# Shared experts of a mixture-of-experts layer: the rows of a tile are normalised at the end of the tile two ahead, not at the head of the one ahead

## The chip, the cores and the metric

The kernel runs on one core of a Trainium2 chip. The metric is the device time in microseconds (us), the median of three executions. A profile of one more execution gives the span, the granted TensorE clock and every instruction with its start and length. PE is TensorE (PEld its weight loads), DVE is VectorE, ACT is ScalarE, POOL is GpSimd, SP is SyncE.

## The reference, cut to what matters

The program is two layers of cross attention and mixture of experts on 32 tiles of 128 tokens with 256 features. The change touches the shared expert of the second layer:

```python
mu = jnp.mean(xf, axis=-1, keepdims=True)
var = jnp.var(xf, axis=-1, keepdims=True)
xn = (xf - mu) * jax.lax.rsqrt(var + LN_EPS) * ln_scale + ln_bias
...                       # router: softmax, top 2, weights w
out = _swiglu(xf, sWg, sWu, sWd)
for e in range(NUM_EXPERTS):
    out = out + w[:, e:e + 1] * _swiglu(xf, Wg[e], Wu[e], Wd[e])
```

where `_swiglu(x, wg, wu, wd)` is `silu(x @ wg) * (x @ wu) @ wd`, with 256 inputs and 512 hidden features, and `xf` is itself the normalised input of the layer (each layer is called as `x + ffn(layernorm(x))`). So the kernel normalises each tile of `X` once, and the result serves the shared expert, and is scattered to the slots of the routed experts.

## The kernel before

The stage is `experts(..., routed=False)`. It runs over n = 32 tiles. Each engine has its own list of work, written out by hand, and `over_shared` (quoted with the functions below) unrolls tiles 0 to 3, loops over tiles 4 to 23 and 24 to 29 in turns of two, and unrolls the rest. Engines meet only through semaphores.

For each tile, **DVE** writes the normalised rows into `f1s_xin` (two TENSOR_SCALAR of 128x256, one for each of the two copies that go to the routed slots, and a small one of 128x4 with the weights: `slot_rows`, lines L1325 and L1327). The last of the three raises `x_ready`, for which two engines wait: **PE** transposes `f1s_xin` (L1413), and **POOL** issues two indirect DMAs that scatter the rows to `slots_in` (L1316). `f1s_xin` has two buffers, by the parity p of the tile. `normalise(i, p)` therefore waits until PE has transposed tile i-2 (`xt_done`) and both scatters of tile i-2 have landed (`sent[p]`).

Numbers are held as a sum of a high and a low part: ACT writes the high part of a transposed tile (`f1s_xT_high`, `f1s_hT_high`), DVE the low part (`rest`, L56: `f1s_xT_low`, `f1s_hT_low`), and each product is three passes on PE, of which the third is the one that reads the low part (L1431). In iteration i the engines do:

- PE: gate product of tile i; transpose of the hidden rows of tile i-1 (L1455); transpose of the input rows of tile i+1 (L1413); up product of tile i; down product of tile i-1
- ACT: silu of tile i; high part of the hidden rows of i-1; high part of the input rows of i+1
- DVE: normalise tile i+1; low part of the hidden rows of i-1; low part of the input rows of i+1; `hid` = up times silu of tile i (L1565); result `f1s_y` of tile i-1 (L1583), which waits for the down product

While this stage runs, the weights of the routed experts are split too. DVE computes low parts of 128x1024 pieces (`low<-raw,high` and `low_down<-raw_down,high_down`, L56), called by `low(...)` at these places: one at the end of each turn of two tiles in the first loop (10 in all), one at the end of each tile in the second loop (6), one after tile 30's iteration, and the remaining seven when all tiles are done.

Of the kernel before, what the change touches and what calls it, by code (L numbers as in the profile page):

```python
# [31 lines left out]
def wait(eng, sem, value):  # L32

    if isinstance(value, int) and value <= 0:
        return
    eng.wait_ge(sem, value)  # L36


def over_tiles(eng, n, body, extra=1):


    first, turns = 4, n // 2 - 1
    for i in range(first):
        body(i, i % 2)
    with eng.Fori(first // 2, turns) as turn:  # L45
        for p in (0, 1):
            body(2 * turn + p, p)
    for i in range(2 * turns, n + extra):
        body(i, i % 2)


def rest(dve, out, whole, high):

    return dve.tensor_tensor(out, whole, high.bitcast(F32), ALU.subtract)  # L56


def within(i, low, high):

    return not isinstance(i, int) or low <= i < high
# [1260 lines left out]
def slot_rows(dve, core, moe, st, dst, t):  # L1322

    for which in range(2):
        dve.tensor_scalar(dst[:, which, 0:D], core.X[:, t, :], st["norm"][:, t, 0:1], st["norm"][:, t, 2:3],  # L1325
                          ALU.subtract, ALU.mult)
    return dve.tensor_scalar(dst[:, :, D:ROW], st["meta"][:, t, :, :], 1.0, None, ALU.mult)  # L1327


def experts(core, io, moe, st, routed):  # L1330
# [3 lines left out]
    n = moe.tiles if routed else moe.nt  # L1334
    N = f"f{moe.layer}{'r' if routed else 's'}_"
    X, ident = core.X, core.ident
    with ExitStack() as ctx:
# [18 lines left out]
        def ring(p, u):  # L1356

            return u if U == 2 else p
# [18 lines left out]
        @block.sync  # L1377
        def _(sp):
            def load(i, p):
                wait(sp, xt_done, i - 1)  # L1380
                sp.dma_start(xin[:, p, 0, :], st["xs"][bass.ds(i * P, P), 0:D]).then_inc(x_in[p], 16)

            def keep(i, p):
                sp.wait_ge(y_ready, i + 1)
                sp.dma_start(core.rows_of(moe.layer)[i], y[:, p, :]).then_inc(kept[p], 16)

            def body(i, p):
                if routed and not gathers and within(i, 0, n):
                    load(i, p)
                if routed and not gathers and isinstance(i, int) and i == 1:  # L1390
                    sp.dma_start(meta[:], st["xs"][:, D:ROW].rearrange("(s p) m -> p s m", p=P)).then_inc(meta_loaded, 16)
                if not routed and within(i, 0, n):
                    keep(i, p)
            over_tiles(sp, n, body)
            if not routed:
                for p in range(2):
                    sp.wait_ge(kept[p], 8 * n)
# [147 lines left out]
        @block.vector  # L1545
        def _(dve):
            def normalise(i, p):
                wait(dve, xt_done, i - 1)
                wait(dve, sent[p], 16 * (i - p))
                slot_rows(dve, core, moe, st, xin[:, p], i).then_inc(x_ready, 1)  # L1550

            def xt(i, p):
                dve.wait_ge(xt_high, i + 1)
                rest(dve, xT[1][:, p, :], XTb[:, 0:D], xT[0][:, p, :]).then_inc(xt_split, 1)

            def ht(i, p, u):
                k, r = i * U + u, ring(p, u)
                dve.wait_ge(ht_high, k + 1)
                rest(dve, hT[1][:], HTb[r][:], hT[0][:]).then_inc(ht_split, 1)

            def multiply(i, p, u):
                k, r = i * U + u, ring(p, u)
                dve.wait_ge(silu_done, k + 1)
                dve.wait_ge(u_done, k + 1)
                dve.tensor_tensor(hid[:], Ub[r][:], sg[:, r, :], ALU.mult).then_inc(hid_ready, 1)  # L1565

            def places():

                dve.wait_ge(meta_loaded, 16)
                dve.scalar_tensor_tensor(out=place[:], in0=meta[:, :, 1], scalar=0.0,  # L1570
                                         in1=st["spare"][:].broadcast_to([P, n]), op0=ALU.is_equal, op1=ALU.mult)
                dve.drain()
                dve.tensor_tensor(place[:], place[:], meta[:, :, 1], ALU.add)
                dve.drain()
                dve.tensor_scalar(place[:], place[:], -1.0, None, ALU.add)
                dve.drain()

            def result(i, p):

                dve.wait_ge(d_done, (i + 1) * U)  # L1580
                if not routed:
                    wait(dve, kept[p], 8 * (i - p))
                    dve.tensor_tensor(y[:, p, :], Yb[:, 0:D], X[:, i, :], ALU.add).then_inc(y_ready, 1)  # L1583
                    return
                wait(dve, added[p], 8 * (i - p))
                dve.tensor_scalar(y[:, p, :], Yb[:, 0:D], gate_of[:, bass.ds(i, 1)], None, ALU.mult)  # L1586
                dve.tensor_copy(index[:, p:p + 1], place[:, bass.ds(i, 1)]).then_inc(y_ready, 1)  # L1587

            def next_index(i, p):

                wait(dve, x_in[p], 8 * (i - p))
                dve.tensor_copy(from_index[:, p:p + 1], place[:, bass.ds(i, 1)]).then_inc(index_ready, 1)

            if not routed:
                normalise(0, 0)
            if gathers:
                next_index(0, 0)
                next_index(1, 1)
            xt(0, 0)

            def body(i, p):
                if not routed and within(i, 0, n - 1):
                    normalise(i + 1, 1 - p)
                if gathers and within(i, 0, n - 2):
                    next_index(i + 2, p)
                for u in range(U):
                    if u == 0:
                        if within(i, 1, n + 1):
                            ht(i - 1, 1 - p, U - 1)
                        if within(i, 0, n - 1):  # L1610
                            xt(i + 1, 1 - p)
                    elif within(i, 0, n):
                        ht(i, p, u - 1)
                    if within(i, 0, n):
                        multiply(i, p, u)
                    if u == 0 and within(i, 1, n + 1):
                        if routed and not gathers and isinstance(i, int) and i == 1:
                            places()
                        result(i - 1, 1 - p)

            def low(down, k, sem, count):

                high, low, raw = core.pieces(down)(k)
                dve.wait_ge(sem, count)
                rest(dve, low, raw, high)

            if routed:
                over_tiles(dve, n, body)
            else:
                over_shared(dve, n, body, lambda k: low(False, k, core.high_ready[1], 10),  # L1630
                            lambda k: low(True, k, last_high, k + 1))
                for k in range(10, 16):
                    low(False, k, last_high, k - 2)
                low(True, 7, last_high, 14)
# [41 lines left out]
def over_shared(eng, n, body, gate_up, down):  # L1676

    for i in range(4):
        body(i, i % 2)
    with eng.Fori(2, 12) as turn:  # L1680
        for p in (0, 1):
            body(2 * turn + p, p)
        gate_up(turn - 2)
    with eng.Fori(12, n // 2 - 1) as turn:
        for p in (0, 1):
            body(2 * turn + p, p)
            down(2 * turn + p - 24)
    for i in range(n - 2, n + 1):
        body(i, i % 2)
        if i == n - 2:  # L1690
            down(6)
# [84 lines left out]
```

## Time and profile before

| | us |
|---|---|
| median of three executions | 2097.14 |
| lowest and highest | 2094.9, 2097.69 |
| the profiled execution, own time | 2102.69 |
| its span | 2101.0 |
| mean granted TensorE clock | 0.945 |
| the shared experts, from the first normalised tile to the last result | 1546.27 to 1724.0 |

The profiled execution was 5.55 us longer than the median. A share of busy time says how much of the span an engine had an instruction in work; what an instruction waited for stands in brackets at the end of its row in the timeline.

### The profile page before, as it was taken

To read this page: it belongs to the slowest core of one execution; us is meant where nothing else is said; L and a number is where in the kernel's file an instruction comes from. 1 tells how busy PE (TensorE), PEld (TensorE's weight loads), DVE (VectorE), ACT (ScalarE), POOL (GpSimd) and SP (SyncE) were. 2 spreads that over 40 slices of the span, in tenths; PEclk is the share of its full clock that TensorE was granted. 3 is DMA by queue.
4 is the path that set the end of the run, shared out by engine and by line. 5 is a ranking of instruction groups with operands and counts; after the bars stand their busy time and mean duration, and the time that the engine had idled before them with its cause. 6 is when DMAs were issued, how large, how long until landed. Compare 5 with 4: busy or idle time off the path is not lost. (4 is left out here: it accounts for less than half of the span.)

```text
span 2101.0 us, 49216 instructions
## 1 busy us (share of the span) xinstructions
PE 1860.2 (89%) x14556; PEld 1577.0 (75%) x14557; DVE 1187.5 (57%) x2863; ACT 837.1 (40%) x1757; POOL 757.0 (36%) x1292
## 2 busy tenths in 40 slices
PE   5999995739999999999985899999559979999997
PEld 4888884638888888888874677777447767888886
DVE  4787885963333333333335788888566674444443
ACT  3766675512222222222223666666432242222222
POOL 4877773013333232323221232332233322333333
PEclk9999998569999999999997999999779999999999
DMA  6511110201111111111114711111112213333332
GB/s 217 182 45 37 45 38 27 81 13 29 27 28 27 27 27 27 27 27 27 27 21 138 240 63 53 60 63 54 46 41 73 73 55 53 52 55 54 51 55 38
DMA packets 116454, 122.09 MB, mean 58 GB/s; under 512 B 21568, under 2 KB 105536, under 8 KB 116384
## 3 DMA queue, kind: packets, MB, share of 16 engines
q1 hardware_dynamic: 90224, 85.85, 13.0%
q0 software_dynamic: 26160, 35.34, 10.2%
q8 instruction: 40, 0.66, 0.1%
q14 instruction: 30, 0.25, 0.0%
HBM read 64.12 MB, written 48.63 MB: 54 GB/s over the span
## 5 line engine op out<-in xcount | busy, mean ns | idle before, releaser
L56 DVE TENSOR_TENSOR f0r_hT_low<-bank,f0r_hT_high 128x512 fp32r<-128x512 f32 x134 | 92.7, 691 | 335.5 <-ACT f0r_hT_high L1514 335.5
L1504 ACT ACTIVATE f0r_sg<-bank 128x512 f32<-128x512 f32 x134 | 80.0, 597 | 473.1 <-PE bank L1431 473.1
L723 ACT COPY a_weightsT<-bank 128x512 f32<-128x512 f32 x256 | 148.1, 592 | 110.5 <-PE bank L889 107.5
L1431 PE MATMUL bank<-high,f0r_xT_high 128*128 x536 | 180.6, 418 | 8.2 <-issue 7.4
L1431 PE MATMUL bank<-low,f0r_xT_high 128*128 x536 | 167.7, 394 | 0.0
L1431 PE MATMUL bank<-high,f0r_xT_low 128*128 x536 | 166.9, 392 | 0.0
L718 ACT ACTIVATE a_scores<-a_scores 128x512 f32<-128x512 f32 x256 | 160.9, 641 | 9.9 <-POOL a_scores L384 9.7
L889 PE MATMUL bank<-ident,a_scores 128*128 128x128 f32 x1024 | 155.4, 280 | 0.7 <-ACT a_kT L707 0.4
L384 POOL TENSOR_TENSOR a_scores<-a_scores,a_mx 128x512 f32<-128x512 f32 x128 | 131.7, 1039 | 46.6 <-DVE a_mx L505 46.6
L1504 ACT ACTIVATE f1r_sg<-bank 128x512 f32<-128x512 f32 x71 | 42.5, 599 | 251.2 <-PE bank L1431 251.2
L889 PEld LDWEIGHTS bank<-ident,a_scores 128*128 128x128 f32 x1024 | 116.3, 144 | 24.0 <-issue 20.4
L1657 POOL TENSOR_TENSOR f0r_turn_taken<-eps 128x1 f32<-128x1 f32 x67 | 12.8, 191 | 336.2 <-DVE f0r_index L1587 331.9
L901 PE MATMUL bank<-a_weightsT,a_vsb 128*32 128x128 f32 x2048 | 103.4, 283 | 25.1 <-ACT a_weightsT L723 12.9
L56 DVE TENSOR_TENSOR f1r_hT_low<-bank,f1r_hT_high 128x512 fp32r<-128x512 f32 x71 | 49.1, 692 | 132.6 <-ACT f1r_hT_high L1514 132.6
L1658 POOL DMA_INDIRECT out<-f1r_y,f1r_index x71 | 111.2, 1567 | 34.3 <-issue 17.8
L1658 POOL DMA_INDIRECT sums<-f0r_y,f0r_index x67 | 106.5, 1590 | 35.9 <-issue 35.6
L1431 PEld LDWEIGHTS bank<-low,f0r_xT_high 128*128 128x128 f32 x536 | 101.2, 189 | 23.0
L1431 PEld LDWEIGHTS bank<-high,f0r_xT_low 128*128 128x128 f32 x536 | 100.8, 188 | 23.3
L1316 POOL DMA_INDIRECT slots_in<-f1s_xin,m_slot x64 | 61.6, 962 | 125.9 <-DVE f1s_xin L1327 115.8
L1431 PE MATMUL bank<-high,f1r_xT_high 128*128 x284 | 96.4, 420 | 6.1 <-issue 5.2
L1565 DVE TENSOR_TENSOR f0r_hid<-bank,f0r_sg 128x512 f32<-128x512 f32 x134 | 92.1, 687 | 7.4 <-PE bank L1431 1.1
L397 POOL TENSOR_TENSOR a_nvar<-a_nmv,eps 128x1 f32<-128x1 f32 x64 | 12.1, 189 | 230.5 <-DVE a_nmv L545 230.5
(275 smaller groups left out, 4761.7 us busy)
## 6 DMA issues: line engine op xcount, KB each, us to landing
f1r_xin<-slots_in SPq DMA_DIRECT2D x71, 128.0 KB, 2.1
slots_in<-a_zeros SPq DMA_DIRECT2D x32, 258.0 KB, 2.7
a_ctxT<-ctx SPq DMA_DIRECT2D x64, 128.0 KB, 2.1
raw<-L_ffn_w SPq DMA_DIRECT2D x2, 4096.0 KB, 15.5
X<-a_xw SPq DMA_DIRECT2D x64, 128.0 KB, 2.0
sums<-a_xw SPq DMA_DIRECT2D x32, 128.0 KB, 1.9
raw_down<-L_ffn_w SPq DMA_DIRECT2D x1, 4096.0 KB, 19.4
rows<-r_rows SPq DMA_DIRECT2D x32, 128.0 KB, 1.7
```

The lines of the kernel that those rows point to most:

```text
L56: return dve.tensor_tensor(out, whole, high.bitcast(F32), ALU.subtract)
L384: pool.tensor_tensor(s, s, m, ALU.subtract).then_inc(shifted, 1)
L718: act.activation(SM[:, p, j, :], SM[:, p, j, :], ACT.Exp, scale=1.0 if first else D ** -0.5).then_inc(probs, 1)
L723: act.copy(PTs[:, j % 2, :], PT[j % 2][:]).then_inc(pt_copied, 1)
L889: last = pe.transpose(PT[j % 2][:, x * P:(x + 1) * P], SM[:, p, j, x * P:(x + 1) * P], ident[:])
L901: last = pe.matmul(O[x * VROW:(x + 1) * VROW, j * P:(j + 1) * P], vsb[:, p, h, :], PTs[:, j % 2, x * P:(x + 1) * P], start=True, stop=True)
L1316: pool.indirect_dma_start(out=st["xs"], out_offset=bass.IndirectOffsetOnAxis(ap=st["slot"][:, which, t:t + 1], axis=0), in_=rows[:, slot, ...
L1431: last = pe.matmul(out, lhs(a, c), w(b, c), start=start and number == 0 and c == 0, stop=stop and number == 2 and c == chunks - 1)
L1504: act.activation(sg[:, r, :], Gb[r][:], ACT.Silu).then_inc(silu_done, 1)
L1565: dve.tensor_tensor(hid[:], Ub[r][:], sg[:, r, :], ALU.mult).then_inc(hid_ready, 1)
L1657: pool.tensor_tensor(turn_taken[:, p:p + 1], core.eps[:], core.eps[:], ALU.add).then_inc(turns, 1)
L1658: pool.indirect_dma_start(out=core.sums[moe.layer], out_offset=bass.IndirectOffsetOnAxis(ap=index[:, p:p + 1], axis=0), in_=y[:, p, :], in ...
```

## The change

`normalise` is called for tiles 0 and 1 ahead of the loop, and then for tile i+2 at the end of iteration i, in place of tile i+1 at its head. No other engine's list is edited.

```diff
             if not routed:
                 normalise(0, 0)
+                normalise(1, 1)
             if gathers:
                 next_index(0, 0)
                 next_index(1, 1)
             xt(0, 0)
 
             def body(i, p):
-                if not routed and within(i, 0, n - 1):
-                    normalise(i + 1, 1 - p)
                 if gathers and within(i, 0, n - 2):
                     next_index(i + 2, p)
                 for u in range(U):
...
                         result(i - 1, 1 - p)
+                if not routed and within(i, 0, n - 2):
+                    normalise(i + 2, p)
```

Between the end of one iteration and the head of the next, DVE's list holds at most one thing: the weight piece of `low(...)` that `over_shared` puts behind `body`, and the loop's branch. So the change shows in three places, all on DVE.

Ahead of the loop, where tiles 0 and 1 are prepared. Before:

```order
L1325 TENSOR_SCALAR f1s_xin<-X,m_norm 128x256 x2
L1327 TENSOR_SCALAR f1s_xin<-m_meta 128x2x2
L56 TENSOR_TENSOR f1s_xT_low<-bank,f1s_xT_high 128x256
L1325 TENSOR_SCALAR f1s_xin<-X,m_norm 128x256 x2
L1327 TENSOR_SCALAR f1s_xin<-m_meta 128x2x2
L56 TENSOR_TENSOR f1s_xT_low<-bank,f1s_xT_high 128x256
L1565 TENSOR_TENSOR f1s_hid<-bank,f1s_sg 128x512
```

After:

```order
L1325 TENSOR_SCALAR f1s_xin<-X,m_norm 128x256 x2
L1327 TENSOR_SCALAR f1s_xin<-m_meta 128x2x2
L1325 TENSOR_SCALAR f1s_xin<-X,m_norm 128x256 x2
L1327 TENSOR_SCALAR f1s_xin<-m_meta 128x2x2
L56 TENSOR_TENSOR f1s_xT_low<-bank,f1s_xT_high 128x256 x2
L1565 TENSOR_TENSOR f1s_hid<-bank,f1s_sg 128x512
```

The rows of tile 1 are now normalised ahead of the low part of tile 0's transposed input (`f1s_xT_low`), instead of behind it.

At the end of a turn of two tiles in the first loop (tiles 4 to 23), where `low<-raw,high` is the weight piece; behind the branch the loop's body begins again. Before:

```order
L1583 TENSOR_TENSOR f1s_y<-bank,X 128x256
L56 ISA
L56 TENSOR_TENSOR low<-raw,high 128x1024
L1680 REGISTER_ALU
L1680 COMPARE_AND_BRANCH
```

After:

```order
L1583 TENSOR_TENSOR f1s_y<-bank,X 128x256
L1325 ISA x2
L1325 TENSOR_SCALAR f1s_xin<-X,m_norm 128x256 x2
L1327 ISA
L1327 TENSOR_SCALAR f1s_xin<-m_meta 128x2x2
L56 ISA
L56 TENSOR_TENSOR low<-raw,high 128x1024
L1681 REGISTER_ALU
L1681 COMPARE_AND_BRANCH
```

The two large TENSOR_SCALAR and the small one now stand between the result `f1s_y` and the weight piece; at the head of the loop's body, where they stood, `f1s_hT_low` is now first.

In the second loop (tiles 24 to 29), from the result of one tile, over its weight piece, to the low part of the hidden rows in the next. Before:

```order
L1583 TENSOR_TENSOR f1s_y<-bank,X 128x256
L1624 REGISTER_ALU
L56 ISA
L56 TENSOR_TENSOR low_down<-raw_down,high_down 128x1024
L36 REGISTER_ALU
L1325 ISA x2
L1325 TENSOR_SCALAR f1s_xin<-X,m_norm 128x256 x2
L1327 ISA
L1327 TENSOR_SCALAR f1s_xin<-m_meta 128x2x2
L56 TENSOR_TENSOR f1s_hT_low<-bank,f1s_hT_high 128x512
```

After:

```order
L1583 TENSOR_TENSOR f1s_y<-bank,X 128x256
L36 REGISTER_ALU
L1325 ISA x2
L1325 TENSOR_SCALAR f1s_xin<-X,m_norm 128x256 x2
L1327 ISA
L1327 TENSOR_SCALAR f1s_xin<-m_meta 128x2x2
L1625 REGISTER_ALU
L56 ISA
L56 TENSOR_TENSOR low_down<-raw_down,high_down 128x1024
L56 TENSOR_TENSOR f1s_hT_low<-bank,f1s_hT_high 128x512
```

The weight piece `low_down` and the normalising have changed places; the order of all else is as it was. In iterations without a weight piece nothing stands between the old place and the new one, and only the number of the tile that is normalised differs.

## Rows read from the trace of the kernel before

**Rows 1.** The page: the span, and the busy time of each engine.
```profile
span 2101.0 us, 49216 instructions
PE 1860.2 (89%) x14556; PEld 1577.0 (75%) x14557; DVE 1187.5 (57%) x2863; ACT 837.1 (40%) x1757; POOL 757.0 (36%) x1292
```

**Rows 2.** Busy time by stretch; the first five are cut where gate products begin.
```profile
core 0: us, PE busy (x) PEld busy (x) DVE busy (x) ACT busy (x) POOL busy (x), PEclk, DMA share, GB/s
1563.64:1568.49 4.85, 4.85 (x32) 4.28 (x31) 2.85 (x7) 1.35 (x3) 1.93 (x2) 1.00 0.23 82
1573.36:1578.48 5.12, 5.08 (x32) 4.27 (x31) 2.95 (x7) 1.35 (x3) 1.92 (x2) 1.00 0.22 72
1599.93:1605.76 5.83, 5.08 (x32) 4.27 (x31) 4.09 (x8) 1.45 (x3) 1.92 (x2) 1.00 0.19 68
1605.76:1610.66 4.90, 4.90 (x33) 4.27 (x31) 2.95 (x7) 1.35 (x3) 1.91 (x2) 1.00 0.23 82
1573.36:1715.91 142.55, 130.47 (x783) 110.96 (x781) 94.91 (x198) 43.29 (x85) 49.87 (x52) 1.00 0.20 72
1760.00:1800.00 40.00, 39.38 (x244) 34.51 (x243) 18.23 (x41) 11.03 (x25) 14.32 (x17) 1.00 0.33 54
```

**Rows 3.** Who waited for whom, from 1573.36 to 1715.91 (total us, times, longest).
```profile
PE bank L1413 <- DVE f1s_xin L1327: 12.0, 16, 0.8
```

**Rows 4.** Timeline of the tile from 1599.93 (start, length, engine, work, [idle before]).
```profile
1600.33 0.42 DVE L1583 TENSOR_TENSOR f1s_y<-bank,X 128x256 f32<-128x256 f32 x1 [0.86 <-PE bank L1431]
...
1600.67 1.22 DVE L56 TENSOR_TENSOR low<-raw,high  x1
...
1601.32 0.60 PE L1455 MATMUL bank<-ident,f1s_hid 128*128 128x128 f32 x4
...
1601.80 0.73 DVE L1325 TENSOR_SCALAR f1s_xin<-X,m_norm 128x256 f32 x2
...
1602.45 0.16 DVE L1327 TENSOR_SCALAR f1s_xin<-m_meta 128x4 f32 x1
...
1602.67 0.44 PE L1413 MATMUL bank<-ident,f1s_xin 128*128 128x128 f32 x2 [0.75 <-DVE f1s_xin L1327]
1602.71 0.69 DVE L56 TENSOR_TENSOR f1s_hT_low<-bank,f1s_hT_high 128x512 fp32r<-128x512 f32 x1
...
1602.89 0.96 POOL L1316 DMA_INDIRECT slots_in<-f1s_xin,m_slot  x1 [3.60 <-DVE f1s_xin L1327]
...
1604.15 0.96 POOL L1316 DMA_INDIRECT slots_in<-f1s_xin,m_slot  x1 [0.30 <-issue]
```

**Rows 5.** Timeline of the next tile, from 1605.76.
```profile
1606.19 0.42 DVE L1583 TENSOR_TENSOR f1s_y<-bank,X 128x256 f32<-128x256 f32 x1 [0.90 <-PE bank L1431]
...
1606.69 0.74 DVE L1325 TENSOR_SCALAR f1s_xin<-X,m_norm 128x256 f32 x2
...
1608.47 0.69 DVE L56 TENSOR_TENSOR f1s_hT_low<-bank,f1s_hT_high 128x512 fp32r<-128x512 f32 x1 [0.96 <-ACT f1s_hT_high L1514]
...
1609.08 0.41 DVE L56 TENSOR_TENSOR f1s_xT_low<-bank,f1s_xT_high 128x256 fp32r<-128x256 f32 x1
...
1609.51 0.69 DVE L1565 TENSOR_TENSOR f1s_hid<-bank,f1s_sg 128x512 f32<-128x512 f32 x1
...
1610.18 0.64 PE L1431 MATMUL bank<-high,f1s_hT_low 128*128 128x256 f32 x4
```

**Rows 6.** Timeline of DVE at the stage's start.
```profile
1546.92 0.16 DVE L1327 TENSOR_SCALAR f1s_xin<-m_meta 128x4 f32<-128x4 f32 x1
1548.26 0.42 DVE L56 TENSOR_TENSOR f1s_xT_low<-bank,f1s_xT_high 128x256 fp32r<-128x256 f32 x1 [1.19 <-ACT f1s_xT_high L1509]
1548.61 0.87 DVE L1325 TENSOR_SCALAR f1s_xin<-X,m_norm 128x256 f32<-128x256 f32 x2
```

**Rows 7.** The scatters (line L1316): min/median/max ns, and time to landing.
```profile
L1316 POOL DMA_INDIRECT slots_in<-f1s_xin,m_slot x64: 954/959/1107, 1548.0 to 1714.3; - x64
DMA to landing us min/median/max: 2.4/2.6/3.0
```

## The prediction

> **What bounds the kernel now.** I read the page first: PE is busy for 89% of a span of 2101.0 us, DVE for 57% [rows 1]. A move of DVE's work pays only where PE waits for DVE. So I cut the stage at the starts of gate products and read the busy time by stretch [rows 2]. An undisturbed tile, still in the unrolled part, takes 4.85 us, and PE is busy for all 4.85 of them: that is PE's own pace. The 26 tiles from 1573.36 to 1715.91 take 142.55 us, which is 5.48 each. Two kinds stand side by side: a tile of 5.83 us with DVE busy for 4.09, and one of 4.90 us with DVE busy for 2.95. The difference of 1.14 us on DVE is a weight piece.
>
> The list of waits says what PE waits for: over those 26 tiles its transposes of the input rows (L1413) wait for DVE's last normalising instruction, 16 times for 12.0 us in all [rows 3]. PE waits for nothing else there. The timeline of the slow tile shows how it comes about [rows 4]: the result of an older tile starts at 1600.33, the weight piece at 1600.67 for 1.22 us, and only at 1601.80 the normalising, which ends at 1602.61 (1602.45 + 0.16). PE began its transposes of the hidden rows at 1601.32, and has its next transpose at 1602.67, after 0.75 us idle. In the next tile the normalising starts 0.50 us behind the result (1606.69 against 1606.19) [rows 5], and PE loses at most 0.05 us. So a weight piece ahead of the normalising costs one late start on PE. Sixteen normalisings stand behind a piece: ten at the heads of turns in the first loop, six in the second; the piece behind iteration 30 has no normalising behind it.
>
> **The change part by part.** The number of instructions on each engine's path is the same: 96 normalising instructions and 64 scatters, in the same order.
>
> In iterations without a weight piece, the normalising stays at its place in DVE's sequence, but for the tile one later. PE then finds its rows ready a whole tile early. In a loop tile this is worth 4.90 − 4.85 = 0.05 us, in the first loop tile 5.12 − 4.85 = 0.27 us [rows 2]; in the unrolled tiles nothing.
>
> In the 16 tiles with a piece, the normalising now goes ahead of it, and PE's 5.83 should fall to 4.85: 0.98 us each. The sum is 16 × 0.98 + 9 × 0.05 + 0.27 = 16.4 us. The same from the whole stretch: 142.55 − 26 × 4.85 = 16.45 us.
>
> What is late next? The weight piece itself is needed by nobody in this stage, but the low part of the hidden rows now comes directly behind it. I rebuild the DVE sequence of such a tile from distances between starts, with the gate's start as zero. The result starts at 0.43 (1606.19 − 1605.76) and the normalising 0.50 later, at 0.93 [rows 5]. From a normalising to the next start it is 0.91 us (1602.71 − 1601.80), from a weight piece to the next start 1.13 us (1601.80 − 1600.67) [rows 4]; the latter contains the loop's branch, as this piece ends a turn. So the piece starts at 1.84 and the hidden low part at 2.97, against 2.71 in a tile without a piece (1608.47 − 1605.76), where it waits for ACT. It takes 0.69 us and ends at 3.66. The pass of PE that reads it starts at 4.42 (1610.18 − 1605.76) [rows 5], so 0.76 us are to spare. The input low part follows 0.61 us behind at 3.58, and `hid` 0.43 us behind that at 4.01, until 4.70. `hid` is read by the hidden transposes of the next tile, 4.85 + 1.39 = 6.24 (1601.32 − 1599.93) [rows 4]: 1.5 us to spare.
>
> Six tiles in the second loop have a piece each, without a lighter tile between. There DVE's cycle decides: 0.50 + 0.91 + 1.13 + 0.61 + 0.43 + 0.69 = 4.27 us, and between `hid` and the result some setting of registers, not more than the 0.27 us by which the first loop tile was longer. That is 4.54 us, under 4.85. Should I be wrong by 0.5 us, six tiles would lose 0.2 each, 1.2 us.
>
> Ahead of the loop, tile 1 is normalised before the low part of tile 0's input. The first normalising ends at 1547.08 (1546.92 + 0.16); the second would take 0.89 (0.73 + 0.16), or 1.03 with the 0.87 that it took when it ran beside a scatter, and end by 1548.1. The low part started at 1548.26, having waited 1.19 us for ACT [rows 6]. Hidden in that wait; without it, 0.9 us would be lost once.
>
> The wait for `sent` moves too: tile i+2 now waits for the scatters of tile i at the end of iteration i. POOL's first scatter starts 0.28 us behind the normalising (1602.89 − 1602.61), the second 1.26 later and takes 0.96 [rows 4], landing takes 2.6, at most 3.0 us [rows 7]: 5.1 to 5.5 us. DVE asks two tiles later, after 2 × 4.85 − 0.81 = 8.89 us. 3.4 us remain. The scatters come a tile earlier, but the stage ends behind the last tile with DVE's remaining seven pieces; they start when PE is done, so that end moves with the tiles, and no more.
>
> One thing the trace does not show: a weight piece beside a scatter. Now the piece runs from 1.84 to 3.06, and the first scatter would start at 1.74 + 0.28 = 2.02. The nearest row is the normalising at the stage's start, 0.87 instead of 0.73 us beside a scatter [rows 6], and the longest scatter, 1107 ns against a median of 959 [rows 7]. So the bounds are: nothing, and 0.14 us on the piece, by that row; if a whole scatter had to be waited out, 0.96. I take nothing to 0.14, which fits into the 0.76 us that are to spare, and in the second loop into 4.85 − 4.54 = 0.31.
>
> The Trainium skill bears on this place: SBUF — State Buffer, section "Who interferes with whom", says that a VectorE instruction with two inputs in SBUF contends with a GpSimd instruction that reads SBUF, that whichever comes first keeps the ports to its end, and that tensor_tensor does not hold up the writing of descriptors (which the page calls inferred). By it the piece, which comes first, would hold back the scatter by up to 1.04 us and lose nothing itself; a scatter has 3.4 us to spare, so the sum would be the same. No row here shows the pair.
>
> I take 16.2 us, a little under the sum, since it is not certain that a loop tile reaches the 4.85 of an unrolled one: with 4.90 the gain is 142.55 − 26 × 4.90 = 15.15 us. The profiled execution, 2102.69 us with a span of 2101.0, would become 2086.5 with 2084.8. It lay 5.55 above the median of 2097.14, so I take the gain from the median: 2097.1 − 16.2 = 2080.9, rounded to 2081 us.
>
> **The rivals.**
>
> *The piece waits out one scatter.* If the weight piece, though it starts 0.18 us earlier, is stretched by a scatter's 0.96 us, the hidden low part ends at 4.62 and is 0.20 late in ten tiles; in the second loop DVE's cycle is 5.50, 0.65 over PE's, six times. 16.2 − 2.0 − 3.9 = 10.3 gained: 2087 us. For it speaks the 0.87 us; against it that this was 0.14 and not 0.96.
>
> *The other side: the piece waits out both.* The second scatter starts 1.26 behind the first, at 3.28, when a piece stretched to 4.02 is still running. With 1.92 us the hidden low part is 1.16 late in ten tiles (11.6 us) and the cycle is 6.46, 1.61 over, six times (9.7 us). 16.2 − 21.3 = −5.1: 2102 us, slower. It decides where the stretch d fulfils 10 (d − 0.76) + 6 (d − 0.31) = 16.2, that is d = 1.6 us. Nothing in the profile is stretched so.
>
> *The change does nothing: the buffers aren't free.* If the scatters of a tile landed too late, `normalise` would stand waiting and the piece behind it too. At two tiles of 5.48, less 0.81, it has 10.15 us; issue takes 2.5, so landing must take 7.6 us to eat the whole gain, and over 6.0 to be felt. The longest is 3.0 [rows 7]. 2097 us.
>
> *PE's clock.* PE would be busy without a break for some 150 us. If its granted clock fell, the gain would shrink. Rows speak against: 1.00 in the fully busy tile, and 1.00 from 1760 to 1800 with 39.38 of 40 us busy [rows 2]. At half clock for 16 us, half the gain is gone: 2089 us.
>
> **How the numbers follow.** The forecast has 0.86; one scatter waited out 0.04, clock 0.03 (both still faster), nothing 0.04, slower 0.03. Changes of 0.2%, about 4 us, can be told from none. Faster therefore 0.86 + 0.04 + 0.03 = 0.93, same 0.04, slower 0.03. The forecast's own range is 15.15 to 16.45 us of gain, widened by the 1.2 us of the second loop and by the spread of the runs, 2.8 us: 2077 to 2086. The other cases hold 0.14, so the range may leave out all but the edge of the first; I keep 2077 to 2086.
>
> **What would show it.** The stage's waits of L1413 for DVE's L1327 fall from 12.0 us (PE) to near nothing, and 26 tiles take 126 to 128 us from gate to gate, in the second loop as in the first. The normalising starts 0.5 us behind the result in every tile, the hidden low part 1.13 us behind the piece, without PE waiting for it. The piece keeps 1.22 us; the scatter may be later. The routed stage begins some 16 us earlier and is as long as before. A new wait of PE for the low part, a wait of DVE for the scatters, or pieces above 1.5 us would prove me wrong.

## The result and the profile after

The changed kernel takes 2082.24 us (median of six runs, 2079.18 to 2085.88), the kernel before 2096.48 us (six runs, 2094.9 to 2098.04). The ratio is 0.9933, with a 95% interval of 0.9919 to 0.9946: faster by 14.2 us, between 11 and 17. In a later set of five runs the ratio was 0.9919 (0.9905 to 0.9932).

The busy time by stretch of the kernel after, cut at the starts of gate products as in [rows 2]: an unrolled tile, the first loop tile, a light tile, a tile with a weight piece, and the same 26 tiles.

```profile
core 0: us, PE busy (x) PEld busy (x) DVE busy (x) ACT busy (x) POOL busy (x), PEclk, DMA share, GB/s
1561.30:1566.15 4.85, 4.85 (x32) 4.27 (x31) 2.85 (x7) 1.35 (x3) 1.93 (x2) 1.00 0.23 82
1571.05:1576.20 5.15, 5.07 (x32) 4.25 (x31) 2.95 (x7) 1.35 (x3) 1.93 (x2) 1.00 0.19 62
1590.85:1595.74 4.89, 4.89 (x32) 4.27 (x31) 2.95 (x7) 1.35 (x3) 1.93 (x2) 1.00 0.25 88
1595.74:1600.60 4.86, 4.86 (x32) 4.27 (x31) 3.94 (x8) 1.35 (x3) 2.65 (x2) 1.00 0.21 75
1571.05:1698.06 127.01, 126.93 (x782) 111.25 (x781) 92.61 (x198) 41.74 (x85) 61.06 (x52) 1.00 0.23 80
```

The 26 tiles fell from 142.55 to 127.01 us, by 15.54. The tile with a piece, 5.83 before, now takes 4.86. But the light tile, one without a piece (4.90 before, 4.89 now), and the first loop tile (5.12 before, 5.15 now) are as they were. POOL's busy time in the tile with a piece rose from 1.92 to 2.65 us.

The list of waits over these 26 tiles (total us, times, longest). PE's own row of [rows 3] is gone; one wait of its weight loads is left.

```profile
POOL slots_in L1316 <- DVE f1s_xin L1327: 59.0, 26, 3.3
...
DVE f1s_hT_low L56 <- ACT f1s_hT_high L1514: 9.4, 10, 1.0
...
PEld bank L1413 <- DVE f1s_xin L1327: 0.3, 1, 0.3
```

The timeline of a tile with a piece, from 1595.74, which answers to [rows 4]:

```profile
1596.14 0.43 DVE L1583 TENSOR_TENSOR f1s_y<-bank,X 128x256 f32<-128x256 f32 x1 [0.86 <-PE bank L1431]
...
1596.51 0.74 DVE L1325 TENSOR_SCALAR f1s_xin<-X,m_norm 128x256 f32 x2
...
1597.16 0.17 DVE L1327 TENSOR_SCALAR f1s_xin<-m_meta 128x4 f32 x1
1597.23 1.22 DVE L56 TENSOR_TENSOR low<-raw,high  x1
...
1597.57 0.38 PE L1413 MATMUL bank<-ident,f1s_xin 128*128 128x128 f32 x2
1597.60 1.69 POOL L1316 DMA_INDIRECT slots_in<-f1s_xin,m_slot  x1 [2.50 <-DVE f1s_xin L1327]
...
1598.52 0.69 DVE L56 TENSOR_TENSOR f1s_hT_low<-bank,f1s_hT_high 128x512 fp32r<-128x512 f32 x1
...
1599.13 0.41 DVE L56 TENSOR_TENSOR f1s_xT_low<-bank,f1s_xT_high 128x256 fp32r<-128x256 f32 x1
...
1599.47 0.69 DVE L1565 TENSOR_TENSOR f1s_hid<-bank,f1s_sg 128x512 f32<-128x512 f32 x1
1599.59 0.96 POOL L1316 DMA_INDIRECT slots_in<-f1s_xin,m_slot  x1 [0.30 <-issue]
...
1600.14 0.64 PE L1431 MATMUL bank<-high,f1s_hT_low 128*128 128x256 f32 x4
```

The normalising starts 0.37 us behind the result, the transposes of PE (L1413) wait for nothing, and the weight piece runs between them and the hidden low part, which ends at 1599.21 and is read at 1600.14. The piece keeps its 1.22 us. What grew is the scatter beside it: 1.69 us instead of 0.96.

In the first loop tile PE still waits: the normalising starts 0.77 us behind the result, 0.34 us of them "issue", time in which DVE waits for nothing that the profile shows. The registers that DVE sets there are set in the later turns too, where the distance is 0.50 or less; what makes the first pass longer isn't shown.

```profile
1571.48 0.42 DVE L1583 TENSOR_TENSOR f1s_y<-bank,X 128x256 f32<-128x256 f32 x1 [0.90 <-PE bank L1431]
...
1572.25 0.74 DVE L1325 TENSOR_SCALAR f1s_xin<-X,m_norm 128x256 f32 x2 [0.34 <-issue]
...
1573.12 0.20 PEld L1413 LDWEIGHTS bank<-ident,f1s_xin 128*128 128x128 f32 x2 [0.32 <-DVE f1s_xin L1327]
```

At the stage's start the low part of tile 0's input waited 0.47 us for ACT, where it had waited 1.19 [rows 6]; the second normalising took its place in that wait.

```profile
1545.96 0.42 DVE L56 TENSOR_TENSOR f1s_xT_low<-bank,f1s_xT_high 128x256 fp32r<-128x256 f32 x1 [0.47 <-ACT f1s_xT_high L1509]
```

### The profile page after: what moved, and what is told of

The parts are those of the page before. It is cut to its first block and busy times, and to the rows that moved or that the text cites. A ratio compares the mean times of both kernels' runs of the same rounds, so it can differ in the third digit from the quotient of the medians.

```text
span 2084.2 us, 49229 instructions
## 1 busy us (share of the span) xinstructions
PE 1857.6 (89%) x14556; PEld 1578.0 (76%) x14557; DVE 1185.1 (57%) x2863; ACT 836.2 (40%) x1757; POOL 769.5 (37%) x1292
## 5 line engine op out<-in xcount | busy, mean ns | idle before, releaser
L1316 POOL DMA_INDIRECT slots_in<-f1s_xin,m_slot x64 | 72.8, 1137 | 99.7 <-DVE f1s_xin L1327 89.6
```

Source lines behind the costliest of these rows:

```text
L1316: pool.indirect_dma_start(out=st["xs"], out_offset=bass.IndirectOffsetOnAxis(ap=st["slot"][:, which, t:t + 1], axis=0), in_=rows[:, slot, ...
```

## The experiments

For each, besides the time, I give the length of the same 26 tiles, from the start of PE's transposes of hidden rows (L1455) that follow the gate of tile 5 to those that follow the gate of tile 31. In the kernel before this is 142.55 us, in the changed one 127.02 (127.01 between the gates above). The stage lies in a span of some 2090 us whose other parts vary from run to run, so this length is the finer measure, and of the kernels with one execution the only one used here. "Tile with a piece" means the distance between two such starts; where two values stand, the first is the first loop's and the second the second loop's.

| kernel | 26 tiles | tile with a piece | time, runs |
|---|---|---|---|
| before | 142.55 | 5.82 to 5.87 | 2096.48, 6 |
| changed | 127.02 | 4.86 to 4.88 | 2082.24, 6 |
| pieces_late_old | 131.27 | (none) | 2103.41, 10 |
| pieces_late_new | 127.09 | (none) | 2100.84, 10 |
| first_loop_only | 132.90 | 4.86 to 4.88; 5.82 to 5.88 | 2088.14, 4 |
| ahead_of_result | 126.62 | 4.87 | 2080.38, 4 |
| double_old | 174.44 | 8.5, one 6.96; 6.88 to 7.01 | 2126.83, 1 |
| double_new | 130.48 | 5.07 to 5.09; 4.98 to 5.21 | 2087.29, 1 |
| reduce_piece | 127.09 | (none) | 2101.17, 1 |
| scalar_piece | 127.20 | (none) | 2100.66, 1 |
| unrolled_late_old | 126.62 | (none) | 2096.25, 1 |
| unrolled_old | 138.77 | 5.63 | 2095.18, 1 |
| as_changed | 127.02 | 4.87 | 2081.82, 5 |
| ahead_again | 126.62 | 4.87 | 2082.37, 5 |

Theory 1 was: the piece between the result and the normalising is the whole cost. Theory 2 was that of my prediction: besides, the rows now come a whole tile earlier.

**Pieces out of the loops, in both orders** (`pieces_late_old`, `pieces_late_new`).

```diff
-                over_shared(dve, n, body, lambda k: low(False, k, core.high_ready[1], 10),
-                            lambda k: low(True, k, last_high, k + 1))
+                over_shared(dve, n, body, lambda k: None, lambda k: None)
+                for k in range(10):
+                    low(False, k, core.high_ready[1], 10)
+                for k in range(7):
+                    low(True, k, last_high, k + 1)
```

> The order of before, with the 17 weight pieces taken out of the loops and put behind the last tile, ahead of the seven that stand there. Theory 1 (the piece between result and normalising is the whole cost): the 26 tiles from the gate of tile 5 to that of tile 31 take 127.0 us as in the changed kernel, PE's waits of L1413 for DVE go but for one of 0.3 us in the first loop tile. Theory 2 (the predictions's: the change also brings the rows a whole tile earlier, worth 0.05 us in a light tile and 0.27 in the first loop tile): 127.6 us here, over a us more than in the next run. By both, the total is 15.5 less and 17 x 1.14 = 19.4 more than before, 2100 us.

> The order of the changed kernel, with the same 17 pieces behind the last tile. Theory 1: without pieces the two orders are one and the same, so 26 tiles take 127.0 us, within 0.3 of the run above, and the first loop tile is 5.13 us in both; total 2100 us. Theory 2: 126.1 us, the first loop tile 4.85.

The busy time by stretch of pieces_late_new, for the first loop tile and for the 26 tiles from gate to gate:

```profile
core 0: us, PE busy (x) PEld busy (x) DVE busy (x) ACT busy (x) POOL busy (x), PEclk, DMA share, GB/s
1568.96:1574.13 5.17, 5.09 (x32) 4.27 (x31) 2.96 (x7) 1.35 (x3) 1.92 (x2) 1.00 0.20 64
1568.96:1696.05 127.09, 127.01 (x783) 111.28 (x781) 74.71 (x182) 41.76 (x85) 49.88 (x52) 1.00 0.23 81
```

The new order gave 127.09 us with the first loop tile at 5.17: theory 2 has fallen. But the old order gave 131.27, not 127.0, so theory 1 isn't the whole either. Its tiles at the heads of turns in the first loop take 5.23 to 5.30 us without any piece, and at those of the second loop 5.10 to 5.14; the others 4.87 to 4.91. DVE's timeline of pieces_late_old, for a tile inside a turn and for one at a turn's head:

```profile
1591.22 0.42 DVE L1583 TENSOR_TENSOR f1s_y<-bank,X 128x256 f32<-128x256 f32 x1 [0.90 <-PE bank L1431]
1591.72 0.74 DVE L1325 TENSOR_SCALAR f1s_xin<-X,m_norm 128x256 f32 x2
...
1596.09 0.42 DVE L1583 TENSOR_TENSOR f1s_y<-bank,X 128x256 f32<-128x256 f32 x1 [0.86 <-PE bank L1431]
1596.97 0.74 DVE L1325 TENSOR_SCALAR f1s_xin<-X,m_norm 128x256 f32 x2 [0.45 <-issue]
```

The normalising comes 0.50 us behind the result inside the turn, and 0.88 behind it where the loop's branch and the registers of the next turn lie between. So at turn heads the normalising stands behind DVE's own branch too, and where no piece covers it, PE loses 0.2 to 0.4 us by it. The times, 2103.41 against 2097.35 (ratio 1.0025, 1.0016 to 1.0035) and 2100.84 (1.0019, 1.0009 to 1.0028), are near the 2100 expected; the first is later by the branches.

**The new order in the first loop alone** (`first_loop_only`).

```diff
+                if piece is not None:
+                    piece()
                 if not routed and within(i, 0, n - 2):
                     normalise(i + 2, p)
```

with `piece` given in the second loop only, and no longer called behind `body` there.

> The changed kernel, but in the second loop the piece stands ahead of the normalising again. Theory 1: ten of the sixteen late starts are gone, 10 x 0.98 = 9.8 us; the second loop's tiles are 5.83 us again, 26 tiles take 132.8, total about 2086.7 from 2096.5. Rival (the loss hangs on the turn's end, with its branch, and not on the piece): nearly all of the 14 to 16 us is kept.

132.90 us, and 2088.14 (ratio 0.9956, 0.994 to 0.9973): the gain is a sum over pieces, ten of one loop and six of the other, and the six cost 0.98 each (132.90 − 127.02 = 5.88). These six are not all at a turn's end, so the rival has fallen.

**VectorE's list without a loop** (`unrolled_late_old`, `unrolled_old`).

```diff
-                over_shared(dve, n, body, ...)
+                for i in range(n + 1):
+                    body(i, i % 2)
+                    if 5 <= i < 24 and i % 2:
+                        low(False, (i - 5) // 2, core.high_ready[1], 10)
+                    if 24 <= i < 31:
+                        low(True, i - 24, last_high, i - 23)
```

(the pieces of the last four lines only in the second of the two; in the first they are behind the last tile).

> As pieces_late_old (order of before, pieces behind the last tile), with VectorE's list for this stage written out tile by tile, without loop, branch and register; the other engines keep their loops. Theory 1 (what is left of the late starts without pieces, 0.37 us at the heads of turns, is VectorE's branch and register setting between result and normalising): 26 tiles fall from 131.3 to 126.6 us, 4.87 each, the first loop tile too. Rival (it comes from PE's or another engine's loop): 131 us again.

> The kernel before with VectorE's list written out in the same way, pieces in their places. Theory 1 (the branch runs under the piece, which is longer, so only the piece is paid): tiles behind a piece take 5.83 us as before, the others 4.87, 26 tiles 142 us. Rival (branch and piece add up): the sixteen tiles shorten by up to 0.37 us, 26 tiles 137 to 138 us, and a part of what the change brings is to be had without it.

Without pieces and without a loop on DVE the old order takes 126.62 us, 4.87 in every tile, the first loop tile too (unrolled_late_old, from gate to gate):

```profile
core 0: us, PE busy (x) PEld busy (x) DVE busy (x) ACT busy (x) POOL busy (x), PEclk, DMA share, GB/s
1565.94:1692.56 126.62, 126.62 (x782) 111.41 (x781) 73.36 (x182) 41.73 (x85) 49.87 (x52) 1.00 0.23 81
```

So all that was left of the late starts came from DVE's loop. With the pieces in their places it is 138.77 us, 5.63 in each of the 16 tiles. That is near the rival's 137 to 138, but not for the rival's reason, that branch and piece add up. With a piece in its place the loop adds 0.20 us to the tile (5.83 against 5.63), at the head of a turn and inside it alike. PE's gate and DVE's timeline of such a tile in unrolled_old:

```profile
1597.07 1.09 PE L1431 MATMUL bank<-high,f1s_xT_high 128*128 128x512 f32 x4
...
1597.27 0.42 DVE L1583 TENSOR_TENSOR f1s_y<-bank,X 128x256 f32<-128x256 f32 x1 [0.67 <-PE bank L1431]
1597.61 1.22 DVE L56 TENSOR_TENSOR low<-raw,high 128x1024 fp32r<-128x1024 f32 x1
1598.74 0.73 DVE L1325 TENSOR_SCALAR f1s_xin<-X,m_norm 128x256 f32<-128x256 f32 x2
```

From the result to the normalising it is 1.47 us here (1598.74 − 1597.27) and 1.47 with the loop (1601.80 − 1600.33, [rows 4]): under a piece the branch and the registers behind the result cost nothing. The 0.20 us lie ahead of the result, which starts 0.20 behind the gate here (1597.27 − 1597.07) and 0.40 with the loop (1600.33 − 1599.93). In the kernel before, DVE's list of register instructions (DVEq) has one at the result's line in each of the 26 iterations of the loops; the unrolled list has none:

```profile
L1583 DVEq FUSED_REGOPS  x26: 57/63/82, 1573.7 to 1710.4; - x26
```

So the old order's loss of 15.9 us (142.55 − 126.62) is 12.15 for the pieces (16 × 0.76) and 3.8 for the loops and their registers, of which 3.2 are sixteen times the 0.20.

**Twice the pieces** (`double_old`, `double_new`): an extra instruction of the same kind ahead of each.

```diff
+                    dve.tensor_tensor(sink[:], raw, high.bitcast(F32), ALU.subtract)
                     rest(dve, low_, raw, high)
```

> The order of before, with an extra instruction like the piece (128x1024, two inputs in SBUF, written to a spare tile) ahead of each of the 17 pieces. Theory 1: each late start grows by 1.13 us, so 26 tiles take 142.55 + 16 x 1.13 = 160.6 us, total about 2114.6.

> The changed kernel with the same 17 extra instructions. In its trace the hidden low part starts at 2.78 us from the gate's start in a tile with a piece, so now at 3.91, ending at 4.60, where PE wants it at 4.41: 0.2 us late in ten tiles. In the second loop DVE's cycle of some 4.3 us becomes 5.4, 0.55 over PE's, six times. Sum 5.3 us over the changed kernel: 26 tiles in 132.3 us. Rival (DVE's load counts, not the order): 18 us over it, as in the run above. The scatter beside the pieces takes 1.69 us if it gets the port between the two, about 2.8 if it has to wait out both.

In the new order a second piece costs 3.46 us in all, where I had expected 5.3: some 0.2 in each of the sixteen tiles (those of the second loop take 5.09 on average). DVE's timeline of double_new:

```profile
1597.94 0.16 DVE L1327 TENSOR_SCALAR f1s_xin<-m_meta 128x4 f32 x1
1598.02 1.22 DVE L1635 TENSOR_TENSOR f1s_sink<-raw,high 128x1024 f32 x1
1599.15 1.22 DVE L56 TENSOR_TENSOR low<-raw,high  x1
1600.29 0.69 DVE L56 TENSOR_TENSOR f1s_hT_low<-bank,f1s_hT_high 128x512 fp32r<-128x512 f32 x1
```

The hidden low part ends at 1600.98 and PE reads it from 1601.03: the cover of the first piece is nearly used up by the second. In the old order the same instructions cost 31.9 us, a second loop tile 6.96 (1.1 more, as expected) but a tile behind the pieces of a turn's end in the first loop 8.5, in nine of ten. There PE's wait grew to 1.88 us, and afterwards its products took nearly twice as long (the eight below take 1.10 us otherwise). PE's timeline and the busy time by stretch of double_old:

```profile
1588.82 0.44 PE L1414 MATMUL bank<-ident,f1s_xin 128*128 128x128 f32 x2 [1.88 <-DVE f1s_xin L1327]
...
1590.85 1.91 PE L1432 MATMUL bank<-high,f1s_hT_high 128*128 128x256 f32 x8
```

```profile
1584.94:1590.30 5.36, 3.48 (x19) 2.76 (x18) 4.44 (x8) 1.45 (x3) 0.96 (x2) 0.98 0.12 41
1590.30:1593.40 3.10, 3.10 (x14) 2.91 (x14) 0.69 (x1) 0.00 (x0) 0.96 (x1) 0.50 0.24 85
1700.00:1740.00 40.00, 28.74 (x170) 23.98 (x169) 29.75 (x53) 14.37 (x24) 11.28 (x12) 1.00 0.16 56
```

The granted clock is 0.50, that is 1.2 instead of 2.4 GHz, in the second stretch, which lies behind the pause. The last line holds the six pauses of the second loop, 1.78 to 1.92 us each, and there it stays at 1.00: what sets them and the tenth turn of the first loop apart isn't shown. The lower clock costs 1.54 us more in each of nine tiles, 13.9 in all: 160.6 + 13.9 = 174.5.

**What holds the scatter** (`reduce_piece`, `scalar_piece`): real pieces behind the last tile, other instructions in their places.

```diff
-                    rest(dve, low_, raw, high)
+                    dve.tensor_reduce(sink[:], raw.rearrange('p (a b) -> p a b', b=256), AX.X, ALU.add)
```

and, in the second, `dve.tensor_scalar(sink[:], raw, 1.0, None, ALU.mult)`.

> The changed kernel with the real pieces behind the last tile and, in their places, a reduction of 128x1024 from one input in SBUF. It is of about the same length as the piece. Theory A (it takes two inputs in SBUF to hold up a scatter): all scatters take 0.96 us. Theory B (any long VectorE instruction on SBUF does): those beside it take about 1.6. The 26 tiles take 127 us by both; the total is some 19 above the changed kernel, since the pieces come late.

> As the run above, with a tensor_scalar of 128x1024 f32, one input and output in SBUF, in place of the reduction. The small one of 256 takes 0.41 us, so this may take 0.6 to 1.1 us. If it holds the scatter, which starts 0.37 us behind it, the scatter takes 0.96 plus what is left of it, 1.2 to 1.7 us; if only two inputs do, 0.96. The 26 tiles take 127 us.

DVE and POOL in reduce_piece:

```profile
1595.01 1.21 DVE L1635 TENSOR_REDUCE f1s_sink<-raw 128x4 f32 x1
...
1595.38 0.96 POOL L1316 DMA_INDIRECT slots_in<-f1s_xin,m_slot  x1 [2.50 <-DVE f1s_xin L1327]
```

and in scalar_piece:

```profile
1596.20 0.69 DVE L1635 TENSOR_SCALAR f1s_sink<-raw 128x1024 f32 x1
...
1596.57 1.15 POOL L1316 DMA_INDIRECT slots_in<-f1s_xin,m_slot  x1 [2.50 <-DVE f1s_xin L1327]
```

and POOL in double_new, beside the two pieces shown above:

```profile
1598.38 2.83 POOL L1316 DMA_INDIRECT slots_in<-f1s_xin,m_slot  x1 [2.50 <-DVE f1s_xin L1327]
```

A reduction of 1.21 us leaves the scatter at 0.96. The tensor_scalar holds it to 1597.72, which is 0.83 us behind its own end (1596.89). The piece of the changed kernel ends at 1598.45 and its scatter at 1599.29, 0.84 behind; the second piece of double_new ends at 1600.37 and the scatter at 1601.21, 0.84 behind. Three lengths of cover and one distance behind its end: all but the first 0.1 us of a scatter's 0.96 comes when the VectorE instruction is done, and the scatter doesn't get in between two that follow without a gap. It is not a matter of two inputs alone (theory A), and not of length either (theory B). The reduction also writes only 4 columns where the other two write 1024, so the runs don't tell whether it is how it reads or what it writes that spares the scatter.

**The normalising in DVE's wait for PE** (`ahead_of_result`, and once more beside the changed kernel as `ahead_again` and `as_changed`).

```diff
+                    if not routed and within(i, 0, n - 2):
+                        normalise(i + 2, p)
                     if u == 0 and within(i, 1, n + 1):
...
                         result(i - 1, 1 - p)
-                if not routed and within(i, 0, n - 2):
-                    normalise(i + 2, p)
```

> The changed kernel, with the normalising of tile i+2 between hid and the result of iteration i, where DVE waits some 0.85 us for PE. Now the rows really are ready earlier, by over 1 us. Theory 1: the first loop tile falls from 5.15 to 4.85 and the light tiles from 4.89 towards 4.85, so 26 tiles take 126.1 to 126.8 us, 0.2 to 0.9 less than in the changed kernel; the total shows no difference from it. Rival: the result comes later by what the normalising takes over DVE's wait, and with it the pieces and low parts, so that PE waits for low parts: 128 us or more.

> The changed kernel itself, beside the next run on the same chip. Its gain over before should be 15.5 us as its trace shows for the stage, a ratio of 0.9926.

> ahead_of_result once more, on the same chip as the run above, to see whether it beats the changed kernel. By its trace it is 0.4 us faster in the 26 tiles: 126.62 against 127.02. Theory: no difference that can be measured, within 0.2% of it. Rival (the 1.9 us between the medians of the two so far is real): 1.5 to 2.5 us faster.

DVE's timeline of ahead_of_result:

```profile
1595.07 0.73 DVE L1325 TENSOR_SCALAR f1s_xin<-X,m_norm 128x256 f32 x2
1595.72 0.16 DVE L1327 TENSOR_SCALAR f1s_xin<-m_meta 128x4 f32 x1
1596.05 0.42 DVE L1583 TENSOR_TENSOR f1s_y<-bank,X 128x256 f32<-128x256 f32 x1 [0.17 <-issue]
```

Now the normalising ends before the result begins, DVE no longer waits for PE there, and all 26 tiles, the first loop tile too, take 4.87: 126.62 us. That is 0.4 less than in the changed kernel. The medians on one chip are 2082.37 and 2081.82 (ratios to before 0.9914, 0.9899 to 0.993, and 0.9919, 0.9905 to 0.9932): no difference that can be measured, and the 1.9 us between the earlier medians wasn't real. It takes away the last wait, but I can't call it faster than the changed kernel.

## Why the prediction was right, and where it was wrong

*What bounds the kernel, and the late starts.* Right: sixteen tiles waited for a normalising behind a piece, 0.98 us each; they now take 4.86 to 4.88 us instead of 5.82 to 5.87. Sixteen times the measured 0.97 is 15.5 us, and 15.54 is what the 26 tiles lost. The list of waits had shown only 12.0 us for this [rows 3], as a matmul's end, from which PE's idle time of 0.75 us is counted, is modelled. The row of PE's weight loads in the tile of [rows 4] has the price:

```profile
1602.66 0.20 PEld L1413 LDWEIGHTS bank<-ident,f1s_xin 128*128 128x128 f32 x2 [0.98 <-DVE f1s_xin L1327]
```

*"PE then finds its rows ready a whole tile early."* This step was wrong, and so is the sentence on the change, ahead of the prediction, that the number of the tile differs. `normalise(i + 2)` at the end of iteration i is `normalise((i + 1) + 1)` at the head of the next: the same tile, at the same place in DVE's list wherever no piece or branch lies between. In the order shown there the rows of a light tile stand where they stood. So the terms of 9 × 0.05 and 0.27 us could not come. They were 0.7 of the 16.4 us; measured were 0.1 on the light tiles and −0.05 on the first loop tile (5.12 and 5.17 between the starts of its hidden transposes). `pieces_late_new` (5.17 in the first loop tile) shows this, and `ahead_of_result`, which does bring the rows earlier, gains just those 0.4 us. For the same reason the scatters don't come a tile earlier, and the wait for them is asked at the same distance as before; that it stays hidden was right. (By the prediction's own numbers a landing would be felt from 8.89 − 2.50 = 6.4 us on, not 6.0; the longest after the change is 3.7.)

*The new sequence of DVE.* Right in what it concluded, with smaller numbers: from the gate's start I had put the normalising at 0.93, the piece at 1.84, the hidden low part at 2.97 and `hid` at 4.01; they are at 0.77, 1.49, 2.78 and 3.73. I had taken the distance from a normalising to the next start, 0.91, with register setting in it that doesn't lie ahead of a piece; it is 0.72. So 0.93 us are to spare for the hidden low part (1600.14 − 1599.21) and not 0.76. DVE's cycle in the second loop was put too high as well, at 4.54: in double_new, where DVE waits for nothing there, it is 5.09 with two pieces, so some 5.09 − 1.13 = 3.96 with one. That is also why a second piece cost 3.46 us and not 5.3: for it I had expected a cycle of 5.4.

*The weight piece's 1.13 us "contains the loop's branch".* The branch runs under the piece and adds nothing: without a loop the distance is 1.13 too (1598.74 − 1597.61). I charged all of the late start to the piece. By the runs 0.76 of the 0.97 us is the piece, and 0.20 the register setting ahead of the result, which counts only while the normalising is late. The sum doesn't change, since the move takes both out of PE's way. But without pieces the branch lies open, and the move would still be worth 4.2 us (131.27 − 127.09), where the prediction had only the 0.7 of its wrong step.

*A piece beside a scatter.* The bound from the nearest row, 0.14 us on the piece, was looked for on the wrong engine: the piece keeps 1.22 us, the scatter goes from 0.96 to 1.69. The scatters of the changed kernel (min/median/max ns, and us to landing):

```profile
L1316 POOL DMA_INDIRECT slots_in<-f1s_xin,m_slot x64: 957/963/1689, 1545.7 to 1697.0; - x64
...
DMA to landing us min/median/max: 2.4/2.6/3.7
```

A scatter held up by 0.73 us is in its 3.4 us of cover, so both rivals of a stretched piece fell. The Trainium skill, SBUF — State Buffer, section "Who interferes with whom", has whoever starts first keep the shared ports to its end, and for that the trace agrees: the piece, which started first, keeps 1.22 us, and the scatter ends 0.84 us behind it. It also has a tensor_tensor leave the writing of descriptors alone, as an inference; here such an instruction held an indirect DMA from 0.96 to 1.69 us, and the measurement decides.

*The start of the stage and the clock.* Right: the second normalising went into ACT's wait, and PE's granted clock stayed at 1.00 through 127 us of unbroken work.

*The total.* 16.2 us were forecast and 14.2 measured between the medians, 16.8 between the profiled spans (2101.0 and 2084.2), of which only 15.5 lie in these 26 tiles. From the first normalised tile to the last result it is 177.8 us before (1546.27 to 1724.03) and 162.2 after (1543.96 to 1706.19), 15.5 less as well; ahead of it the second execution was 2.3 us shorter and behind it 1.0 longer, where no instruction was changed. That is spread of the runs: the six of the changed kernel lie within 6.7 us. Against 15.5 the forecast's 16.2 is 0.7 too high, which is the size of the wrong step's terms.

## What to carry to other kernels

Work that nobody in the stage waits for goes behind the work that the bounding engine waits for, and a loop's branch and register setting count as such work: look at what stands between the releasing event and the instruction that releases the next engine. When a call moves from the head of an iteration to the end of the one before, rewrite both indices to the same iteration before giving the move a depth. And read the wait that a new neighbour may cause on both engines.

## What the runs showed of the hardware that was not expected

- A pause of PE of 1.88 us was followed by a stretch at a granted clock of 0.50 in nine of ten turns of double_old's first loop. In the tenth the same 1.88 us had no such effect, nor had the six pauses of 1.78 to 1.92 us in its second loop, nor the pauses of 0.75 us in the kernel before. Where this happens, a wait made longer costs more than its own length: 8.50 against 6.96 us for the tile.
- An indirect DMA of POOL doesn't finish until 0.83 to 0.84 us behind the end of a tensor_tensor with two inputs in SBUF (1.22 us long, or two in a row) or a tensor_scalar of 128x1024 f32 in SBUF (0.69 us) that began before it; a reduction of 1.21 us from one input, which writes 4 columns, left it at 0.96.
- DVE's branch and register setting are 0.38 us between two instructions at a turn's head when nothing long runs under them (0.88 against 0.50), and nothing under a piece of 1.22 us (1.47 with and without a loop). A register setting ahead of an instruction that waits for another engine isn't hidden: the result starts 0.20 us later behind the gate with the loop than without. In the first pass of the loop the same distance is 0.27 us longer than in the later ones (0.77 against 0.50), for a reason that isn't shown.
